# A vision transformer layer: preparation reordered, paired transposes, and waits in place of two barriers

## The edit

The clears of the scratch tensor move from SyncE's queue to ScalarE's, SyncE takes three of ScalarE's sixteen placements, and the ring row of the first band is set by VectorE instead of a transfer that SyncE waits for. The product of csum and count is made ahead of the adding of the five copies. The second transpose of a batch (the last 64 channels of each token) takes two tokens at once, and ScalarE copies its result in two pieces. The turning of the output weights moves from ahead of the convolution into preparation. The barriers behind the projection and behind the convolution become waits on single semaphores; in the last batch x is projected and stored first, and the first gated tile is multiplied in two halves.

```diff
 # SyncE
-            sp.wait_ge(consts_set, 7)
-            sp.wait_ge(prep_pool, 1)
-            clear(...)   # four, now on ScalarE
-            sp.dma_start(band[0][:, 0, LEAD:LEAD + ROWF], zeros[:, :]).then_inc(ring_zeroed, 16)
-            sp.wait_ge(ring_zeroed, 16)
...
-            place_weights(sp, 0)
+            place_weights(sp, 0, range(PATCH))
+            place_weights(sp, 1, range(SP_ROWS))
 # ScalarE
-            place_weights(act_e, 1)
+            act_e.wait_ge(consts_set, 8)
+            nc.scalar.activation(tvar[:, 0:1], half_neg[:, 0:1], ACT.Square)
+            act_e.wait_ge(prep_pool, 1)
+            clear(...)   # four
+            place_weights(act_e, 1, range(SP_ROWS, PATCH))
 # VectorE
-            for s in range(2):
-                dve.wait_ge(shifted_loaded[s], 16)
             dve.wait_ge(prep_pool, 1)
-            own(nc.vector.tensor_tensor(wf[:, :, 0:DIM], w_sh[:, 0, :, :], w_sh[:, 1, :, :], ALU.add))
-            for s in range(2, NSHIFT):
+            dve.wait_ge(cleared, 64)
+            own(nc.vector.tensor_copy(wf[:, :, DIM], cnt[:, :]))
+            own(nc.vector.tensor_tensor(wf[:, :, 0:DIM], csum[:, :].unsqueeze(1).to_broadcast([128, NCHUNK, DIM]),
+                                        cnt_neg[:, :].unsqueeze(2).to_broadcast([128, NCHUNK, DIM]), ALU.mult))
+            for s in range(NSHIFT):
                 dve.wait_ge(shifted_loaded[s], 16)
                 own(nc.vector.tensor_tensor(wf[:, :, 0:DIM], wf[:, :, 0:DIM], w_sh[:, s, :, :], ALU.add))
-            for j in range(NCHUNK):
-                own(nc.vector.scalar_tensor_tensor(wf[:, j, 0:DIM], csum[:, :], cnt_neg[:, j:j + 1], wf[:, j, 0:DIM],
-                                                   ALU.mult, ALU.add))
-            own(nc.vector.tensor_copy(wf[:, :, DIM], cnt[:, :]))
 # TensorE, projection
-                        for q in range(QUAD):
-                            last = nc.tensor.transpose(ps[:, hf, 128 * q:128 * q + 128], xn[s][:, q, 128 * hf:128 * hf + 128], ident[:, :])
+                        for q in range((QUAD, QUAD // 2)[hf]):
+                            cols = xn_rest[s][:, 2 * q:2 * q + 2, :].rearrange("p l d -> p (l d)") if hf else xn[s][:, q, 0:128]
+                            last = nc.tensor.transpose(ps[:, hf, 128 * q:128 * q + 128], cols, ident[:, :])
 # ScalarE, projection, second half
+                            for odd in range(2):
+                                rows = slice(PART[1] * odd, PART[1] * (odd + 1))
+                                last = nc.scalar.activation(xnT[s][0:PART[1], 1, 2 + odd:2 + QUAD:2, :],
+                                                            ps[rows, 1, 0:QUAD * 64].rearrange("p (j b) -> p j b", j=QUAD // 2), ACT.Copy)
 # all engines: leave(eng, 2) and leave(eng, 3) removed; ScalarE, VectorE and GpSimd then wait in projected(eng)
 # TensorE, ahead of the convolution: turning of w_out removed (now in preparation)
+                if g == 0:
+                    pe.wait_ge(proj_ready, 2 * NBATCH)
+                    pe.wait_ge(gate_ready, 2 * NBATCH - 1)
+                elif g == 1:
+                    pe.wait_ge(gate_ready, 2 * NBATCH)
 # SyncE, last batch: x stored, then first_tokens(), then the rest
+                    if not on(0):
+                        first_tokens()
 # GpSimd, first gated tile
+                    pool.wait_ge(conv_kept_act, NGROUP // 2)
+                    pool.wait_ge(conv_kept_dve, NGROUP // 2)
+                    nc.gpsimd.tensor_tensor(g[:, :, 0, :], g[:, :, 0, :], y[:, :, 0, :], ALU.mult).then_inc(half_gated, 1)
...
+                    nc.gpsimd.tensor_tensor(g[:, :, 1, :], g[:, :, 1, :], y[:, :, 1, :], ALU.mult).then_inc(y_ready, 1)
```

More of the change, by code:

```diff
@@ L48 @@
 EDGE_OPS = 6
+SP_ROWS = 3
 PATCH_SLOT = [2 if w in COPY_POOL else (w - sum(v < w for v in COPY_POOL)) % 2 for w in range(GRID)]
@@ L184, in build @@
     cls_v = pr2.take("cls_v", [128, 1])
+    woT = pr2.take("woT", [HALF, 2, DIM + 1])
     r2 = Region(big)
@@ L199, in build @@
     hin = [r2.take(f"hin{s}", [128, QUAD, HCOL]) for s in range(2)]
-    xn = [r2.take(f"xn{s}", [128, QUAD, DIM + PART[1]]) for s in range(2)]
+    xn = [r2.take(f"xn{s}", [128, QUAD, DIM]) for s in range(2)]
+    xn_rest = [r2.take(f"xn_rest{s}", [128, QUAD, PART[1]]) for s in range(2)]
     assert r2.at <= big + 4 * BAND * PITCH
@@ L338, in hold, with projected @@
                 eng.sem_inc(carried, 1)
+    def projected(eng):
+        eng.wait_ge(proj_ready, 2 * NBATCH)
+        eng.wait_ge(gate_ready, 2 * NBATCH)
+        eng.wait_ge(short_ready, 2 * NBATCH)
+        eng.wait_ge(silu_ready, 2 * NBATCH)
+        eng.wait_ge(halo_ready, NBATCH)
+        for p in range(2):
+            eng.wait_ge(proj_stored[p], 32 * (NBATCH // 2))
+            eng.wait_ge(short_stored[p], 32 * (NBATCH // 2))
+            eng.wait_ge(gate_stored[p], 16 * (NBATCH // 2))
     def leave(eng, n):
@@ L383, in lay_out, with place_weights @@
         return eng.activation(dst, src, ACT.Copy) if eng is nc.scalar else eng.tensor_copy(dst, src)
-    def place_weights(eng, odd):
+    def place_weights(eng, odd, rows):
         eng.wait_ge(*((prep_dve, 1) if odd else (half_scaled, 1)))
-        for i in range(PATCH):
+        for i in rows:
             src = w_sc[8 * i:8 * i + 8, CH * NSHIFT * odd:CH * NSHIFT * (odd + 1), :].rearrange("p (s c) d -> p s (c d)", c=CH)
@@ L414, in _ @@
                 sp.dma_start(dst, src).then_inc(tables_loaded, 16)
-            sp.wait_ge(consts_set, 7)
-            sp.wait_ge(prep_pool, 1)
[L418 to L431, removed]
-            sp.dma_start(band[0][:, 0, LEAD:LEAD + ROWF], zeros[:, :]).then_inc(ring_zeroed, 16)
-            sp.wait_ge(ring_zeroed, 16)
+            sp.dma_start(w_out_sb[PART[1]:PART[1] + 1, 1, 0:DIM], rep(b_out, 1)).then_inc(wout_loaded, 16)
+            for hf, (d0, n) in enumerate(((0, PART[0]), (PART[0], PART[1]))):
+                sp.dma_start(w_out_sb[0:n, hf, 0:DIM], w_out[d0:d0 + n, :]).then_inc(wout_loaded, 16)
             def load_band(hh, s, lo, hi):
@@ L551, in step2, with store_x, store_short @@
                     b, p = i - 1, 1 - s
[L552 to L560, removed]
+                    def store_x():
+                        for hf in range(2):
+                            sp.wait_ge(proj_ready, 2 * b + hf + 1)
+                            p0, k = QUAD * b % ROWS, QUAD * b // ROWS
+                            sp.dma_start(proj_scr[hf * HALF:(hf + 1) * HALF, p0:p0 + QUAD, k, :], proj[p][:, hf, :, :]).then_inc(proj_stored[p], 16)
+                    def store_short():
+                        sp.wait_ge(short_ready, 2 * b + 2)
+                        sp.dma_start(short_scr[0:128, bass.ds(QUAD * b, QUAD), :].rearrange("p l b -> p (l b)"),
+                                     short[p][:, 0, :]).then_inc(short_stored[p], 16)
+                        sp.dma_start(short_scr[128:DIM, bass.ds(QUAD * b, QUAD), :].rearrange("p l b -> p (l b)"),
+                                     short[p][0:PART[1], 1, :]).then_inc(short_stored[p], 16)
+                    for store in ((store_short, store_x) if on(0) else (store_x, store_short)):
+                        store()
+                    if not on(0):
+                        first_tokens()
                     sp.wait_ge(gate_ready, 2 * b + 2)
@@ L570, in load_tokens, with first_tokens @@
                              proj_scr[d0:d0 + HCG, :, :, :].rearrange("d p k b -> (d p) (k b)")).then_inc(src_loaded[s][u], 16)
+            n = NBATCH // 2
+            def first_tokens():
+                for s in range(2):
+                    sp.wait_ge(proj_stored[s], 32 * n)
+                for g in range(NSLOT):
+                    for u in range(2):
+                        load_tokens(g, u)
             for i in range(NBATCH + 1):
                 step2(i, i % 2, i // 2, lambda d: 0 <= i - d < NBATCH)
[L574 to L577, removed]
-            for s in range(2):
[L579 to L582, removed]
+                if 0 <= i - LATE_STEPS - 3 < 16:
+                    load_filter(i - LATE_STEPS - 3)
             for s in range(2):
@@ L585, in _ @@
                 sp.wait_ge(gate_stored[s], 16 * n)
-            leave(sp, 2)
             for g in range(NSLOT, NGROUP):
@@ L624, in _ @@
             load_hb(1)
-            leave(sp, 3)
+            sp.wait_ge(conv_in_psum, NGROUP)
             load_gy(1)
@@ L721, in _ @@
             nc.gpsimd.memset(xnT[0][:, :, 0:2, :], 0.0).then_inc(halo_ready, 1)
+            pool.wait_ge(ones_set, 6)
             def step2(i, s, turn, on):
@@ L732, in _ @@
             batches(pool, step2, 0)
-            leave(pool, 2)
+            pool.wait_ge(conv_in_psum, 1)
+            projected(pool)
             nc.gpsimd.memset(Y[:, :, NTOK:PTOK, :], 0.0).then_inc(y_padded, 1)
-            leave(pool, 3)
             def gated(i):
@@ L743, in gated @@
                 g = gy[s][:, :, 0:DIM].rearrange("p l (h d) -> p l h d", h=2)
```

(131 more changed lines are left out.)

29 lines of the change are left out of this document (17 added, 12 removed).

## The program it belongs to

```python
# x [128, 224, 224, 3]; DIM 192, PATCH 16, 196 tokens + 1 class token per image
tokens = patchify(concat([x, right(x), left(x), down(x), up(x)], -1), 16)   # 3840 features
h = layernorm(tokens) * gamma + beta
h = concat([cls_tok, h @ W + b], 1)                         # [128, 197, 192]

n = layernorm(h)                                            # attention block
x_short = depthwise_conv(n, w_short, 3 taps) + b_short
x_proj, z, v1, v2 = split(n @ w_in + b_in, 4)
filt = (sin_basis @ w_filt + b_filt).T                      # one long filter per channel
y = depthwise_conv(x_proj, filt, 197 taps) * v1 * v2 * silu(z)
h = h + (y + x_short) @ w_out + b_out

m = layernorm(h)                                            # tree of 21 nodes
logits = m @ nodes_in.T; walk down the tree; coeff = gelu(logits) on the path
out = h + coeff @ nodes_out
```

## Where the time went without the edit

| what | before |
|---|---|
| time, median of 3 runs | 1567.1 us (1566.38 to 1567.81) |
| time of the profiled execution | 1569.01 us |
| its span | 1567.0 us |
| TensorE busy | 1471.0 us (94%) |
| VectorE, ScalarE, GpSimd busy | 1192.0, 1040.6, 744.7 us |
| TensorE's granted clock, mean | 0.975 of full speed |
| first patch laid out by VectorE | 79.50 us |
| first gated tile transposed | 1284.44 us |

### Profiler output for the unedited kernel

One profiled execution on the slowest core, in us unless ns is written; L12 is line 12 of the kernel. 1 busy time (PEld: TensorE's weight loads), 2 busy tenths in 40 slices (PEclk: granted clock), 3 DMA queues, 4 the chain that ended last, 5 costly groups with the idle time before them and its releaser, 6 DMA issues. The chain is left out here.

```text
span 1567.0 us, 33941 instructions
## 1 busy us (share of the span) xinstructions
PE 1471.0 (94%) x11884; PEld 1387.5 (89%) x11884; DVE 1192.0 (76%) x2406; ACT 1040.6 (66%) x2326; POOL 744.7 (48%) x891
## 2 busy tenths in 40 slices
PE   5199999999999999996999999999998989999998
PEld 4099999999999999995899999999988988888886
DVE  3368899998898999987877777777763447887886
ACT  0078777788887777885666766666652437777776
POOL 0022323323332233229766667676620018999996
PEclk9599999999999999997999999999998999999999
DMA  5784433345555433423687765656647658999995
GB/s 170 231 295 168 184 141 142 148 167 195 195 195 194 148 141 148 150 83 119 212 229 227 218 213 180 192 178 183 189 155 252 227 190 268 306 306 312 305 313 194
DMA packets 163297, 315.94 MB, mean 202 GB/s; under 512 B 11930, under 2 KB 71806, under 8 KB 161249
## 3 DMA queue, kind: packets, MB, share of 16 engines
q1 hardware_dynamic: 162401, 312.80, 60.0%
q10 hardware_dynamic: 768, 1.48, 0.4%
HBM read 204.55 MB, written 108.98 MB: 200 GB/s over the span
## 5 line engine op out<-in xcount | busy, mean ns | idle before, releaser
L1319 PE MATMUL psum<-wf_parts,xT_hi 128*128 128x388 f32 x1568 | 325.3, 349 | 0.8 <-ACT xT_hi L804 0.8
L710 POOL TENSOR_SCALAR xn<-hin 128x192 f32<-128x192 f32 x200 | 234.6, 1184 | 122.7 <-DMA hin<-h_tokens 122.5
L1319 PEld LDWEIGHTS psum<-wf_parts,xT_hi 128*128 128x128 f32 x1568 | 267.0, 189 | 1.2 <-ACT xT_hi L804 1.2
L1030 DVE TENSOR_TENSOR xT_lo<-psum,xT_hi 128x1024 fp32r<-128x1024 f32 x196 | 238.0, 1214 | 33.6 <-ACT xT_hi L804 33.5
L1307 PE MATMUL psum<-ident,patch 128*128 128x128 f32 x1568 | 205.6, 275 | 35.9 <-DVE patch L383 35.8
L804 ACT ACTIVATE xT_hi<-psum 128x1024 fp32r<-128x1024 f32 x196 | 200.9, 1025 | 57.6 <-PE psum L1307 57.4
L1307 PEld LDWEIGHTS psum<-ident,patch 128*128 128x128 f32 x1568 | 171.0, 141 | 38.5 <-issue 36.1
L1322 PE MATMUL psum<-wf_parts,xT_lo 128*128 128x194 f32 x1568 | 203.2, 272 | 0.0
L1322 PEld LDWEIGHTS psum<-wf_parts,xT_lo 128*128 128x128 f32 x1568 | 202.8, 191 | 0.0
L1457 PE MATMUL psum<-w_out_sb,sh 128*128 128x224 f32 (+1 forms) x800 | 167.9, 355 | 0.1
L811 ACT ACTIVATE psum<-band 128x768 f32<-128x768 f32 x196 | 158.8, 810 | 0.0
(11 more groups left out here) (163 smaller groups left out, 3299.3 us busy)
## 6 DMA issues: line engine op xcount, KB each, us to landing
band<-in_x SPq DMA_DIRECT2D x12, 6048.0 KB, 22.1
gates<-gate SPq DMA_DIRECT2D x50, 448.0 KB, 2.8
gy<-gates SPq DMA_DIRECT2D x50, 448.0 KB, 4.8
src<-x_proj SPq DMA_DIRECT2D x48, 448.0 KB, 4.7
hin<-h_tokens SPq DMA_DIRECT2D x50, 390.0 KB, 4.3
hb<-h_tokens SPq DMA_DIRECT2D x50, 390.0 KB, 4.7
x_proj<-proj SPq DMA_DIRECT2D x100, 192.0 KB, 2.1
h_tokens<-htile SPq DMA_DIRECT2D x14, 1365.0 KB, 5.9
```

What stands on the lines that cost most here:

```text
L710: ins = nc.gpsimd.tensor_scalar(xn[s][:, q, 0:DIM], hin[s][:, q, 0:DIM], hin[s][:, q, DIM:DIM + 1], hin[s][:, q, DIM + 1:DIM + 2], ALU.sub ...
L1030: nc.vector.tensor_tensor(xT_lo[ww % 2][:, :, :].rearrange("p c b -> p (c b)"), ps[:, k:k + 2, :].rearrange("p k b -> p (k b)"), xT_hi[ww ...
L1319: nc.tensor.matmul(o, hi[:, c, :], wf_parts[:, c, :], start=(c == 0), stop=False)
```

## On the chip

Change in run time: -1.2%.

| what | before | after |
|---|---|---|
| time, median | 1567.45 us (1566.38 to 1567.95, 4 runs) | 1549.23 us (1546.78 to 1550.11, 4 runs) |
| ratio | | 0.9883, 95% interval 0.9870 to 0.9896 |
| span of the profiled execution | 1567.0 us | 1544.9 us |
| TensorE busy | 1471.0 us | 1455.2 us |
| VectorE, ScalarE, GpSimd busy | 1192.0, 1040.6, 744.7 us | 1187.9, 1052.5, 757.6 us |

A forecast was written before the change was run, and what follows sets the result against it. The prediction counted four stretches where the path to the end is visible, with TensorE gapless in the projection: 14 + 10 + 5 + 3 = 32 us, 1567.1 - 32 = 1535 us, range 1526 to 1547.

The forecast's parts named there:

- the first term: Preparation: both queues place weights side by side, reads of the placed weights start 15 us earlier; 14 us taken.
- the step from the reads to the first patch: Preparation: VectorE's weight chain shortened by making csum first, pixels still queue behind the reads; 14 us taken in all.
- the step ahead of the reads: Preparation: SyncE's nineteen transfers at 0.83 us end near 31, ScalarE's near 34 to 38; reads start near 41.
- Projection: Projection stage: TensorE busy without a gap; two fewer transposes of 0.1 us in each of 50 batches, 10 us.
- Before the convolution: TensorE's 6.13 us barrier wait and turning of output weights, nearly 10 us, go; token loads must still land: 5 us.
- Behind the convolution: TensorE's 5.98 us idle before the first gated tile shrinks by gating the first half early and moving memsets: 3 us.
- The way to slower: Denser work lowers TensorE's clock from 0.975 to about 0.95, adding some 38 us, ending near 1573; slower given 0.03.

## Looking back

### Why the prediction was right in its direction and wrong in its size

The kernel was forecast at 1535 us, within 1526 to 1547, and took 1549.2: faster, as said, by 18.2 us where 32 were summed from four terms. The main cause of the shortfall is the first term: in the trace the preparation gained 5.3 us where 14 were put down. The start of the projection stage took some 4 us more; the other terms came out near their size or above.

**Preparation, forecast 14 us, measured 5.3 in the trace.** The step that failed is the price of a placement with both queues at work: they were to "place side by side" at the 0.83 us that one of them had needed for each on SyncE's queue, to end near 31 us, and, with some allowance for slowing each other, let the reads of the placed weights start near 41. They did run side by side, but each transfer then took twice as long (1.60 us on SyncE's queue), and the reads started at 51.8 us, only 4.2 earlier than before. The transfers took 8 partitions each. The DMA engines' busy share was 0.44 with SyncE's queue alone (101 GB/s) and 0.46 with two queues placing (124 GB/s): less than half of the engines' time was to be had, by whichever queue. With each placement taken from 16 partitions, on the same two queues and with the same bytes, the share rose to 0.78, the rate to 208 GB/s, the reads started at 40.3 us, and the kernel took 1541.6 us, 7.7 less. So with the reads where the forecast had them, the first patch came at 68.5 us, 12.1 earlier than before the change: the step from the reads to the first patch was nearly right, and the step ahead of the reads was not. With the old order of the queues put back alone the kernel took 1557.0 us, so that reordering is worth 4.5 us (first patch in the traces) to 7.7 us (medians), and no larger gain was lost behind it. The row that could have told it stood in the profile: a queue that issues without a pause while the DMA share stays near 0.44.

The Trainium skill, in "DMA: Bandwidth & Descriptors", section "Why a DMA increments its semaphore by 16 and not by 1", says that a transfer uses the largest number of engines up to 16 that divides the slowest dimension of both sides, and that SyncE's and ScalarE's queues take the lowest-numbered ones; eight partitions would by that stay on the same eight engines from either queue. The traces agree as far as they go: with 8 partitions seven or eight packets were mostly under way at once, from one queue and from two, and with 16 partitions twelve or more for 73% of the stretch in which both queues placed. Which engines these were no view here shows.

**A second part of the same term: turning the output weights early.** The prediction said nothing of what their loads and transposes cost in the preparation. TensorE waited for them until 25.1 us, and its sums of the weights started late: VectorE's copy of the first sum moved from 33.9 to 42.9 us. In the changed kernel that is hidden almost wholly behind the placements (VectorE waits 0.39 us for the reads). With the placements from 16 partitions it was not: moving the turn behind the sums brought the first patch from 68.5 to 65.5 us. The kernel took 1539.8 us in place of 1541.6, a difference that the intervals of the two runs do not settle.

**Projection, forecast 10 us, measured 5.6.** The mechanism was right: a batch went from 8.92 to 8.70 us, 0.22 for two transposes fewer, some 10.8 us over 49 steps. The prediction left out the start of the stage. The pairing leaves half of a tile unwritten, VectorE clears it, GpSimd waits for that before it norms the second batch, and TensorE idled 8.4 us there in place of 3.3. With that wait moved behind the norm the idle time was 3.65 us; with the pairing undone it was 3.34 and the kernel took 1554.7 us, 5.5 more.

**Before the convolution, forecast 5 us, measured 7.9, of which the convolution gave 1.8 back.** The tokens landed sooner than assumed (TensorE waited 1.95 us for them). But the waits that replaced the barrier include the last store of gates, issued behind eight loads of tokens; it landed 10 us after its issue and held the first results in PSUM until 1172.4 us. TensorE waited 2.85 us for room, and its waits inside the convolution grew from 1.0 to 5.4 us. Against that stood a gain that no term names: before the change the granted clock was at its lower level (0.50) from the end of the 6.13 us at the barrier into the convolution, whose first 200 products took 9.3 us; in the changed kernel the clock stayed full there and they took 6.9. With the store issued behind four loads it landed in 5.6 us; the trace of that run had waits between the products instead, so what the order is worth stays open.

**Behind the convolution, forecast 3 us, measured 3.2**, TensorE's idle time falling from 5.98 to 2.78 us. The second half of the first tile then kept it waiting another 1.23 us. The output stage as a whole still gave 1.4 us that was not forecast and whose cause was not sought.

**The way to slower**, a granted clock that falls to 0.95 because the work is denser, didn't come: its mean went from 0.975 to 0.982.

### What to carry to other kernels

Before work is spread over a second queue, look at the DMA share and the GB/s of the stretch with one queue: where the share stands well below full while the queue issues without a pause, suspect the shape of the transfer. Here 16 partitions in each transfer helped (7.7 us) where a second queue had added little. Work moved "early" into a stage with room still enters an engine's order there; ask what it waits for and who stands behind it. A barrier turned into waits on single transfers is no faster than the slowest transfer in the list, and here that one was slow by what had been issued ahead of it. Ask too what the clock does in the gap that goes: a shorter gap can save more than its own length.

### What the runs showed of the hardware

- Two queues with transfers of 40 runs of 2304 bytes from 8 partitions moved 124 GB/s together (DMA share 0.46), SyncE's alone 101 (0.44); with 80 such runs from 16 partitions two moved 208 (0.78). Each busy engine moved 16.8 and 16.7 GB/s in the two cases with two queues.
- A store of 448 KB that lands in 2.8 us in the median of the changed kernel took 10 us behind eight loads of 448 KB each, and 5.6 behind four.
- TensorE's granted clock was 0.50 for the first microseconds of the convolution in the kernel before, which came to it from 6.13 us at a barrier and transposes with gaps, and 1.00 in the changed kernel, which came to it from 1.95 us of idle time.
- Four norms of GpSimd took 4.12 us when they started at once and 6.63 when they started 2.3 us later, while VectorE and ScalarE worked on the first batch; the cause was not tested.
